# Half lookups between gram pieces, relus on one engine and unused matmuls in the tail of a recommendation tower

**Trace summary.** How to read it: one execution, slowest core, us unless ns; L and a number is a source line. 1 busy time by engine, 2 the same in 40 slices (tenths; PEclk the granted TensorE clock), 3 DMA queues, 4 the chain that set the end, 5 groups by cost and what they waited for, 6 DMA issues and landing times.

```text
span 120.0 us, 3513 instructions
## 1 busy us (share of the span) xinstructions
PE 104.5 (87%) x1558; PEld 72.2 (60%) x1558; DVE 66.8 (56%) x126; ACT 34.4 (29%) x51; POOL 66.0 (55%) x75
## 2 busy tenths in 40 slices
PE   4968999999999999999698759999999996416993
PEld 4933545454545545454287649988987975415990
DVE  4089999999999999950034604911354223070022
ACT  4111566270707172433310312401241241001200
POOL 2777776777767777677777677776740000000000
PEclk9999999999999999999999999999999999995589
DMA  1799999999797999212122222221220000000000
GB/s 53 244 260 297 260 260 261 257 261 230 193 238 199 274 250 252 75 44 59 51 49 71 49 57 57 49 66 49 62 53 0 5 0 0 5 0 5 3 0 1
DMA packets 5736, 13.80 MB, mean 115 GB/s; under 512 B 1845, under 2 KB 1845, under 8 KB 5721
## 3 DMA queue, kind: packets, MB, share of 16 engines
q1 hardware_dynamic: 3544, 9.11, 28.8%
q0 software_dynamic: 2176, 4.46, 15.1%
HBM read 13.57 MB, written 0.00 MB: 113 GB/s over the span
## 4 chain that ended last, share of the span: by engine, by line
PE 75%; DVE 12%; issue 6%; DMA 4%; ACT 1%; SPq 0%; DVEq 0%
PE gram L253 13%; PE gram L257 13%; PE layer_ps L287 12%; PE gram L249 12%; PE gram L271 11%; PE layer_ps L318 6%; PE turned L238 5%; DVE grams L500 5%; DMA ids_wide<-small_ids 4%; DVE onehot L515 2%; PE layer_ps L281 2%; PE layer_ps L327 2%; DVE cols L402 2%; DVE rest L525 1%; DVE h L486 1%
## 5 line engine op out<-in xcount | busy, mean ns | idle before, releaser
L219 POOL DMA_INDIRECT rows<-table,ids_sb x68 | 65.2, 959 | 21.8 <-issue 20.4
L515 DVE TENSOR_SCALAR onehot<-ids,row_number 125x512 bf16<-125x512 f16 x72 | 23.3, 392 | 4.1 <-ACT ids L438 4.1
L271 PE MATMUL gram<-cols 128*32 128x28 f32 x1024 | 13.4, 196 | 6.8 <-issue 4.8
L249 PE MATMUL gram<-onehot,table 125*128 125x512 bf16 x72 | 17.0, 379 | 1.0 <-DMA table<-table 1.0
L402 ACT COPY cols<-turned 128x512 f32<-128x512 f32 (+1 forms) x14 | 13.1, 950 | 15.0 <-PE turned L238 15.0
L253 PE MATMUL gram<-onehot,rest 125*128 125x512 bf16 x72 | 17.0, 379 | 0.3 <-DVE rest L525 0.3
L257 PE MATMUL gram<-onehot,low 125*128 125x512 bf16 x72 | 17.0, 379 | 0.0
L271 PEld LDWEIGHTS gram<-cols 128*32 128x32 f32 x1024 | 11.2, 109 | 9.7 <-issue 7.9
L443 ACT COPY cols<-gram 128x512 f32<-128x512 f32 x9 | 9.6, 1064 | 24.2 <-PE gram L257 24.2
L287 PE MATMUL layer_ps<-pairs,w1p 126*128 126x128 f32 x96 | 14.6, 316 | 0.9 <-ACT pairs L432 0.9
L402 DVE COPY cols<-turned 128x512 f32<-128x512 f32 (+1 forms) x6 | 5.6, 939 | 16.9 <-PE turned L238 16.9
(11 more groups left out here) (33 smaller groups left out, 55.2 us busy)
## 6 DMA issues: line engine op xcount, KB each, us to landing
table<-table SPq DMA_DIRECT2D x9, 448.0 KB
ids_wide<-small_ids SPq DMA_DIRECT2D x9, 256.0 KB, 7.0
rows<-table,ids_sb POOLq DMA_INDIRECT x68, 6.1
w1p<-w_pairs SPq DMA_DIRECT2D x1, 756.0 KB
w1d<-w_dense SPq DMA_DIRECT2D x1, 512.0 KB, 7.1
w2s<-w SPq DMA_DIRECT2D x1, 512.0 KB, 11.5
table<-table SPq DMA_DIRECT2D x9, 52.0 KB
dense_sb<-dense SPq DMA_DIRECT2D x1, 256.0 KB, 7.7
```

What stands on the lines that cost most here:

```text
L219: pool.indirect_dma_start(rows[:, t, n, :], None, tables[n], bass.IndirectOffsetOnAxis(ap=ids_sb[:, t, f - 1:f].bitcast(U32), axis=0)).the ...
L249: pe.matmul(found_ps[j % 2], table_halves[:, j % TABLES, 2 * c * D + 1:2 * (c + 1) * D:2], onehot[:, j % HOTS, c, :], start=(c == 0), stop ...
L271: last = pe.matmul(gram_rows[Q * k:Q * (k + 1), q, 0:G], one, one[:, 0:G], start=True, stop=True)
L515: dve.tensor_scalar(onehot[:, j % HOTS, c, :], ids16[0:VP, j % 2, :], row_number[:, c:c + 1], None, ALU.is_equal).then_inc(onehot_ready, 1)
```

**Timings so far.**

| what | before |
| --- | --- |
| time, median of 3 runs (lowest to highest) | 122.34 us (121.66 to 122.47) |
| time of the profiled execution | 121.84 us |
| span of its trace | 120.0 us |
| mean granted TensorE clock, share of full speed | 0.972 |
| TensorE busy (share of span) | 104.5 us (87%) |
| VectorE, ScalarE, GpSimd busy | 66.8, 34.4, 66.0 us |
| TensorE's waits in gram matmuls, no releaser seen ("issue") | 4.8 us in 4 waits |
| TensorE's wait for VectorE's turning of a gram | 0.6 us in 1 wait |
| three transposes of pairs, last tile | 0.92 us |

**Reference program.**

```python
e = stack([tbl_n[ids[:, n]] for n in range(26)], axis=1)          # 512 x 26 x 128
c = concatenate([dense[:, None, :], e], axis=1)                   # 512 x 27 x 128
inter = einsum('bfd,bgd->bfg', c, c)[:, iu, ju]                   # 351 pairs, f < g
h = concatenate([dense, inter, dense], axis=1)                    # 512 x 607
h = maximum(h @ W_top1 + b_top1, 0)                               # 512 x 512
h = maximum(h @ W_top2 + b_top2, 0)                               # 512 x 256
y = h @ W_top3                                                    # 512 x 1
```

**Modification.** The last three of the nine lookups are done in two halves of 256 samples. The first halves stay where the lookups were; the second go behind the last first half and between and behind the two pieces of tile 0's gram, into PSUM of the layers. Each gram is now in two pieces of equal size. The relus of tiles 0 to 2, before shared by ScalarE (lower chunks) and VectorE (upper chunks), are all on ScalarE; the last tile's stay shared. Layer 3 of tile 2 and the dense part of tile 3's first layer move from ahead of the last gram to between its pieces. Six unused matmuls (`keep_warm`) follow the last gram and two follow the transposes of its pairs.

```diff
+PARTS = 3
+LATE = 3
+KEEP = 6
+KEEP_MORE = 2
...
+        HALF = TILES * P // 2
+        FULL = RESIDENT - LATE
+        found_half_ps = [[gram[:, 0, 0:HALF], gram[:, 1, 0:HALF], layer_ps[:, 2, 0:HALF]],
+                         [layer_ps[:, 3, 0:HALF], layer_ps[:, 2, HALF:2 * HALF], layer_ps[:, 3, HALF:2 * HALF]]]
...
+            def look_up_half(j, h):
+                if h == 0 and j < RESIDENT - 1:
+                    pe.wait_ge(found_copied, j - 1)
+                if h == 1 and j == RESIDENT - 1:
+                    pe.wait_ge(found_copied, RESIDENT + 1)
+                for part in range(PARTS):
+                    if h == 0:
+                        wait_for_part(j, part)
+                    for c in range(VC):
+                        if h == 0 and part == 0:
+                            pe.wait_ge(onehot_ready, VC * j + c + 1)
+                        last = pe.matmul(found_half_ps[h][j - FULL], part_of(j, part, c),
+                                         onehot[:, j % HOTS, c, h * HALF:(h + 1) * HALF],
+                                         start=(part == 0 and c == 0), stop=(part == PARTS - 1 and c == VC - 1))
+                last.then_inc(found, 1)
...
+            def wait_for_tile(t):
+                if t > 0:
+                    pe.wait_ge(gram_turned, t)
+                for b in range(BANKS):
+                    pe.wait_ge(group_copied[b], uses(t, NG, b))
...
+            def keep_warm(count):
+                for _ in range(count):
+                    pe.matmul(turned[:, 1, 0, :], identity[:], identity[:], start=True, stop=True)
...
-                look_up(j)
-            pe.wait_ge(cols_zeroed, 1)
+                if j < FULL:
+                    look_up(j)
+                else:
+                    look_up_half(j, 0)
+            early, late = range(0, Q // 2), range(Q // 2, Q)
+            transposes(1, 3)
+            transposes(1, 4)
+            look_up_half(FULL, 1)
             pe.wait_ge(found_copied, RESIDENT)
-            gram_part(0, range(0, 8))
-            transposes(1, 3)
-            gram_part(0, range(8, 16))
-            transposes(1, 4)
-            gram_part(0, range(16, 24))
-            transposes(2, 0)
-            gram_part(0, range(24, Q))
-            layer1_dense(0)
-            transposes(2, 1)
-            gram_part(1, range(0, 16))
-            turn_pairs(0)
-            gram_part(1, range(16, 24))
-            transposes(2, 2)
-            layer1_pairs(0, first)
-            gram_part(1, range(24, Q))
-            layer1_pairs(0, second)
+            wait_for_tile(0)
+            gram_part(0, early)
+            look_up_half(FULL + 1, 1)
+            gram_part(0, late)
+            look_up_half(FULL + 2, 1)
+            layer1_dense(0)
+            wait_for_tile(1)
+            gram_part(1, early)
+            pe.wait_ge(found_copied, RESIDENT + LATE)
+            turn_pairs(0)
+            transposes(2, 0)
+            transposes(2, 1)
+            layer1_pairs(0)
+            gram_part(1, late)
+            transposes(2, 2)
+            layer2(0, range(C1))
...
             layer2(2, range(C1))
-            layer3(2)
-            layer1_dense(3)
             transposes(3, 3)
             transposes(3, 4)
-            gram_part(LAST, range(Q))
+            wait_for_tile(LAST)
+            gram_part(LAST, early)
+            layer3(2)
+            layer1_dense(LAST)
+            gram_part(LAST, late)
+            keep_warm(KEEP)
             turn_pairs(LAST)
-            layer1_pairs(LAST, range(C1))
+            keep_warm(KEEP_MORE)
+            layer1_pairs(LAST)
...
-            def relu_h1(t):
+            def relu_h1(t, banks):
                 act.wait_ge(vec_landed, 16)
-                act.wait_ge(h1_done[0], t + 1)
-                for n in range(2):
-                    last = act.activation(h1[:, n, :], h1_ps[n], ACT.Relu, bias=b1[:, n:n + 1])
-                last.then_inc(h1_relued[0], 1)
+                for b in banks:
+                    act.wait_ge(h1_done[b], t + 1)
+                    for n in (2 * b, 2 * b + 1):
+                        last = act.activation(h1[:, n, :], h1_ps[n], ACT.Relu, bias=b1[:, n:n + 1])
+                    last.then_inc(h1_relued[b], 1)
...
-            relu_h1(2)
+            relu_h1(2, both)
             copy_groups([(3, 2)])
-            relu_h2(2)
+            relu_h2(2, both)
             copy_groups([(3, 3), (3, 4)])
             copy_pairs(LAST)
-            relu_h1(LAST)
-            relu_h2(LAST)
+            relu_h1(LAST, [0])
+            relu_h2(LAST, [0])
```

More of the change, by code:

```diff
@@ L239, in transposes, with part_of, wait_for_part @@
                 last.then_inc(group_turned[b], 1)
+            def part_of(j, part, c):
+                b = j % TABLES
+                upper = slice(2 * c * D + 1, 2 * (c + 1) * D, 2)
+                return (table_halves[:, b, upper], rest_halves[:, b, upper], low[:, b, c * D:(c + 1) * D])[part]
+            def wait_for_part(j, part):
+                if part == 0:
+                    pe.wait_ge(table_landed[j], 32)
+                elif part == 1:
+                    pe.wait_ge(rest_ready, j + 1)
+                else:
+                    pe.wait_ge(low_ready, j + 1)
             def look_up(j):
@@ L245, in look_up @@
                     pe.wait_ge(found_copied, j - 1)
[L246 to L258, removed]
-                last.then_inc(found, 1)
-            def gram_part(t, qs):
[L263 to L267, removed]
+                for part in range(PARTS):
+                    wait_for_part(j, part)
+                    for c in range(VC):
+                        if part == 0:
+                            pe.wait_ge(onehot_ready, VC * j + c + 1)
+                        last = pe.matmul(found_ps[j % 2], part_of(j, part, c), onehot[:, j % HOTS, c, :],
+                                         start=(part == 0 and c == 0), stop=(part == PARTS - 1 and c == VC - 1))
@@ L293, in layer1_dense, with layer1_pairs @@
                 pe.wait_ge(w1d_summed, 1)
-                if t > 0:
-                    pe.wait_ge(h1_relued[0], t)
-                    pe.wait_ge(h1_relued[1], t)
                 for n in range(C1):
+                    if t > 0 and n % 2 == 0:
+                        pe.wait_ge(h1_relued[n // 2], t)
                     layer1(n, w1ds, dense_t[:, t, :], start=True)
-            def layer1_pairs(t, ns):
+            def layer1_pairs(t):
                 pe.wait_ge(w1p_landed, 16)
                 pe.wait_ge(pairs_copied, t + 1)
-                for n in ns:
+                for n in range(C1):
                     for c in range(CHUNKS):
@@ L328, in layer3 @@
                 last.then_inc(y_done, 1)
+            def keep_warm(count):
+                for _ in range(count):
+                    pe.matmul(turned[:, 1, 0, :], identity[:], identity[:], start=True, stop=True)
             pe.wait_ge(identity_ready, 1)
-            for _ in range(WARM):
-                pe.matmul(turned[:, 1, 0, :], identity[:], identity[:], start=True, stop=True)
+            keep_warm(WARM)
             for j in range(RESIDENT):
@@ L337, in _ @@
                     transposes(t, k)
-                look_up(j)
-            pe.wait_ge(cols_zeroed, 1)
-            pe.wait_ge(found_copied, RESIDENT)
-            first, second = range(0, C1 // 2), range(C1 // 2, C1)
-            gram_part(0, range(0, 8))
-            transposes(1, 3)
-            gram_part(0, range(8, 16))
-            transposes(1, 4)
-            gram_part(0, range(16, 24))
+                if j < FULL:
+                    look_up(j)
+                else:
+                    look_up_half(j, 0)
[3 more added lines that the diff above has]
+            look_up_half(FULL, 1)
+            pe.wait_ge(found_copied, RESIDENT)
+            wait_for_tile(0)
[8 more added lines that the diff above has]
+            turn_pairs(0)
             transposes(2, 0)
-            gram_part(0, range(24, Q))
-            layer1_dense(0)
             transposes(2, 1)
-            gram_part(1, range(0, 16))
-            turn_pairs(0)
-            gram_part(1, range(16, 24))
+            layer1_pairs(0)
+            gram_part(1, late)
             transposes(2, 2)
-            layer1_pairs(0, first)
-            gram_part(1, range(24, Q))
-            layer1_pairs(0, second)
+            layer2(0, range(C1))
             transposes(2, 3)
             transposes(2, 4)
-            layer2(0, range(C1))
             layer1_dense(1)
-            gram_part(2, range(0, 16))
+            pe.wait_ge(cols_zeroed, 1)
+            wait_for_tile(2)
+            gram_part(2, early)
             layer3(0)
             turn_pairs(1)
[L371 to L374, removed]
             transposes(3, 0)
+            layer1_pairs(1)
+            gram_part(2, late)
             layer2(1, range(C1))
@@ L382, in _ @@
             transposes(3, 1)
-            layer1_pairs(2, range(C1))
+            layer1_pairs(2)
             transposes(3, 2)
```

(76 more changed lines are left out.)

**Outcome.** New time over old: 0.942, so faster.

The changed kernel takes 114.91 us (114.77 to 114.98 in four runs) against 122.32 us of the kernel before beside it: a ratio of 0.942 (95% interval 0.938 to 0.946), 7.4 us less. The profiled execution took 114.86 us against 121.84 us, its span 113.1 us against 120.0 us.

What follows compares the result with a forecast made beforehand. TensorE was taken to set the pace where the change acts; 1.15 + 0.6 + 1.7 + 2.8 - 0.7 = 5.55 us off gave a forecast of 116.8 us, range 114.8 to 119.3 us.

Steps and rivals of the forecast that it cites:

- The clock in the tail: Behind the last gram: unused matmuls hold the clock, 2.4 us off the last tile's first layer, about 0.4 off three transposes.
- The wait for the copy and for the turning: TensorE's 1.15 us behind the ninth lookup for ScalarE's copy and 0.6 us for the first gram's turning both go.
- The stops inside gram pieces: TensorE's stops without releaser, 1.18 and 1.93 us: half lookups and dense layers between pieces take off 1.7 of 3.1 us.
- The costs: Added on TensorE 0.4 us for 72 more issues and weight loads, on ScalarE 0.3 us for serial relus: 0.7 us.
- The strongest way to the other side: Clock falls, gaps stay, weight loads 2 us, relus 1.5 us, against 1.75 us removed: 124.1 us; slower by over 1%: 0.03.

**Why the prediction was right, and where its sum was off.**

116.8 us was forecast, in a range of 114.8 to 119.3 us, and 114.91 us measured, just inside its lower end: 5.55 us of gain against 7.4 us. The direction and the places were right; the size of the stops in the grams was not, and that the total stayed in the range is in part luck: the costs were 0.5 us higher than forecast, and without that it would have been about 114.4 us, outside the range.

**Main cause.** TensorE no longer stands still around the grams (4.5 us of stops and waits gone) or runs at half clock behind the last one (2.8 us). The tail gave over half, about 4.6 us: its two changes alone, put into the kernel before, brought it to 118.14 us beside a changed kernel of 115.22 us. The half lookups and the order around them gave the rest: with whole lookups in the changed kernel the profiled execution took 118.25 us against 114.86 us, both at the full clock and with the rest of the order the same.

**The clock in the tail: right, 2.8 us forecast and measured.** The first layer of the last tile went from 5.36 to 2.92 us and the transposes from 0.92 to 0.56 us. Without the unused matmuls the clock fell to 0.50 and the layer took 5.46 us although the stop ahead of it stayed short (0.51 us); with the matmuls and a stop of 1.87 us that layer took 2.92 us. So in these traces work for TensorE during VectorE's 2.4 us of turning and halving decides, not the stop ahead. That it is enough in every execution isn't shown: all eight of the changed kernel had a mean granted clock of 0.999 or 1.000, but with the last gram in one piece one of four had 0.971, and with whole lookups three of four had 0.971 to 0.986. 0.50 and 1.00 are the two levels of 1.2 and 2.4 GHz. The Trainium skill, "TensorE: Matmul & The Clock Gate", section "What's actually happening", puts it as "the default state is throttled, and activity releases the throttle"; the traces agree in both directions (in the kernel before the clock also rose from 0.50 to 1.00 at 114.9 us, towards the end of that layer's matmuls).

**The wait for the copy and for the turning: right.** The 1.15 us ahead of the first gram and the 0.6 us ahead of the second were taken off in full, and both are gone. With whole lookups they were back with 0.56 and 0.98 us.

**The stops inside gram pieces: the step that was mis-sized.** The prediction took two of them, 3.1 us, said that instructions seem to come too slowly, and took 1.7 us off. Three stood there, 0.54 + 1.18 + 1.93 = 3.65 us, and 0.59 + 0.33 = 0.92 us is left: 2.7 us off. TensorE stops because its next instructions aren't there yet: all 20 stops inside grams in eight traces end 2.2 to 3.0 us after a 16 KB packet of the instruction queue starts. Counted in its matmul records, the stop in the last gram stands behind record 1479 in every kernel run here, whether 32 or 104 records of the gram are left, and ends 3.1 to 3.8 us after the 128 records ahead of it were begun; the trace of the kernel before alone gives 3.2 us for it. A gram piece runs through 128 records in about 1.3 us, so it stops for up to 1.9 us; with layer 3 and the dense layer in between 0.33 us is left, 0.28 to 0.87 us over the other runs with that order, and with the last gram put back into one piece 1.87 us. A size for the last gram could have been estimated from that.

**The costs: 0.7 us forecast, about 1.2 us found, of another kind.** Half lookups cost next to nothing on TensorE (24 matmuls took 2.62 to 2.73 us, half a whole lookup is 2.60), and the relus on ScalarE nothing that shows (with them shared again the ratio was 0.943 against 0.942, each within 0.01, and the third gram to the last took 19.57 against 19.40 us). What wasn't forecast is VectorE: once three half lookups had left the lookup stage, its one-hot and remainder work was the slower side, and TensorE waited 0.8 us for the ninth table's parts; 0.4 us more it waited for a copy behind the turning of tile 1's gram.

One gain was not in the sum: layer 3 of tile 2 had stood behind VectorE's relu of 0.36 us, and between the pieces of the last gram it no longer waits, about 0.4 us. By the rows the sum is 2.8 + 2.7 + 1.15 + 0.6 - 1.2 = 6.05 us, with these 0.4 us 6.45 us, of the 6.9 us between the two spans. Of the rest 0.3 us lies in tile 2: from the start of its gram to that of its first layer the same 326 records took 12.53 us, before 12.85 us. Its cause stays open.

The strongest way to the other side, 124.1 us, needed the clock to fall in spite of the unused matmuls, the stops to stay, half lookups to show their weight loads and the relus on ScalarE to hold TensorE back. None of the four came.

**What to carry to other kernels.**

Count the instructions ahead of a stop that has no releaser: if it stands at the same count in two orders of the work, and a packet of the instruction queue starts shortly ahead of its end, it belongs to the instruction stream, and longer matmuls among the short ones hide part of it (1.87 us became 0.33 us). Where a last stage waits for another engine, try unused matmuls inside that wait: here the first layer began 0.14 us behind ScalarE's copy with and without them, and it ran at the full clock; look at the clock of several executions, since two variants showed lower ones. When work leaves a stage bound by one engine, look up which engine is next: here VectorE took back 0.8 us at the ninth table.

**What the runs showed of the hardware.**

- TensorE's instructions come in blocks of about 16 KB (12 packets for 0.20 MB). In the last gram the next block could be run 3.1 to 3.8 us after TensorE had begun the one ahead, and at all stops in grams 2.2 to 3.0 us after the start of a packet that itself took about 1 us. Tiny float32 matmuls, 128 records in 1.3 us, run out of instructions.
- Doing three lookups whole took 72 records out of the stream, moved the boundaries and made a stop of 1.75 us in a gram that had none: with such matmuls a change far ahead can cost time behind it.
- Sixteen records of unused float32 matmuls, twelve in VectorE's 2.4 us and four behind the three transposes, kept the granted clock at 1.00 for the 24 records behind them, 2.92 us; without them it fell to 0.50 and they took 5.46 us.
